# Merged output products of one batch, and moved work at both ends, in a conditioned attention kernel

**Profile.** The page is one execution under the profiler, slowest core; times in us unless marked ns, Lnnn a source line. Parts: engine busy times, 40 slices in busy tenths (PEclk is TensorE's granted clock), DMA queues, the critical chain, the costliest instruction groups (busy, mean ns, idle before and its releaser), DMA issues.

```text
span 499.4 us, 8995 instructions
## 1 busy us (share of the span) xinstructions
PE 448.7 (90%) x3570; PEld 219.0 (44%) x3570; DVE 347.2 (70%) x344; ACT 331.6 (66%) x656; POOL 89.0 (18%) x145
## 2 busy tenths in 40 slices
PE   4889917999999999999989999999999999999945
PEld 4646503444444444444444344444444443435513
DVE  6566915687888878788878678787877889940023
ACT  2212503688878778788879778787878788876530
POOL 6206692000202000001011002121212130000000
PEclk9987975699999999999999799999999999999976
DMA  7319806020335530303334214020313120000102
GB/s 218 107 39 303 156 0 254 1 65 13 66 139 179 195 69 15 71 8 89 116 106 140 51 31 110 14 65 12 66 33 89 39 69 9 16 3 14 35 18 87
DMA packets 22263, 38.84 MB, mean 78 GB/s; under 512 B 5550, under 2 KB 14254, under 8 KB 22222
## 3 DMA queue, kind: packets, MB, share of 16 engines
q1 hardware_dynamic: 20478, 37.09, 26.7%
q10 hardware_dynamic: 1744, 1.18, 0.9%
HBM read 19.92 MB, written 14.93 MB: 70 GB/s over the span
## 4 chain that ended last, share of the span: by engine, by line
PE 73%; DVE 8%; POOL 6%; issue 6%; ACT 3%; DMA 2%; SPq 1%; POOLq 0%; DVEq 0%
PE ps L860 23%; PE ps L836 16%; PE ps L818 14%; PE ps L748 13%; DVE mx L549 5%; PE ps L869 4%; ACT ob L640 2%; DMA Wr<-in_L_cond_q_weight_dram 2%; PE ps L743 1%; ACT prob L697 1%; POOL X L407 1%; POOL X L412 1%; POOL lo L429 1%; PE ps L735 1%; DVE hi L585 1%
## 5 line engine op out<-in xcount | busy, mean ns | idle before, releaser
L549 DVE TENSOR_REDUCE mx<-ps 128x2 f32<-128x1024 f32 x256 | 311.2, 1223 | 92.4 <-PE ps L836 90.9
L697 ACT ACTIVATE prob<-ps 128x512 f32<-128x512 f32 x512 | 277.1, 597 | 76.0 <-PE ps L818 69.8
L860 PE MATMUL ps<-prob,vv 128*32 128x256 f32 x2048 | 157.8, 400 | 8.4 <-ACT ob L640 7.9
L836 PE MATMUL ps<-kst,qst 48*128 48x512 f32 x512 | 127.3, 492 | 3.7 <-DVE mx L549 3.6
L818 PE MATMUL ps<-qst,kst 51*128 51x512 f32 x512 | 118.2, 444 | 1.4 <-DMA qst<-mT 1.4
L836 PEld LDWEIGHTS ps<-kst,qst 48*128 48x128 f32 x512 | 50.1, 192 | 82.3 <-issue 72.2
L860 PEld LDWEIGHTS ps<-prob,vv 128*32 128x32 f32 x2048 | 47.6, 110 | 82.6 <-issue 30.6
L818 PEld LDWEIGHTS ps<-qst,kst 51*128 51x128 f32 x512 | 61.6, 190 | 34.9 <-ACT prob L697 21.7
L439 POOL TENSOR_TENSOR mpc<-nm,zeros 128x16 bf16<-128x16 f32 x16 | 3.6, 222 | 197.0 <-DVE nm L554 197.0
L748 PE MATMUL ps<-xT,WT 128*128 128x256 f32 (+1 forms) x112 | 34.5, 433 | 0.6 <-DVE xT L527 0.4
L748 PEld LDWEIGHTS ps<-xT,WT 128*128 128x128 f32 x112 | 19.1, 189 | 12.9 <-issue 10.8
(11 more groups left out here) (72 smaller groups left out, 232.3 us busy)
## 6 DMA issues: line engine op xcount, KB each, us to landing
qst<-q_pieces SPq DMA_DIRECT2D x30, 192.0 KB, 3.6
kst<-k_pieces SPq DMA_DIRECT2D x30, 192.0 KB, 4.5
q_pieces<-hi SPq DMA_DIRECT2D x4, 1024.0 KB, 4.2
k_pieces<-hi SPq DMA_DIRECT2D x4, 1024.0 KB, 5.2
X<-in_x_dram SPq DMA_DIRECT2D x4, 512.0 KB, 8.3
q_pieces<-lo SPq DMA_DIRECT2D x4, 512.0 KB, 5.0
k_pieces<-lo SPq DMA_DIRECT2D x4, 512.0 KB, 6.1
AT<-ob SPq DMA_DIRECT2D x64, 32.0 KB
```

Source lines behind the costliest of these rows:

```text
L549: nc.vector.tensor_reduce(mx[:, p % 2, 2 * r:2 * r + 2], ps[:, bank:bank + 2], AX.X, ALU.max).then_inc(block_taken, 1)
L697: last = nc.scalar.activation(prob[:, v % 4, c, hd], ps[:, bank], ACT.Exp, scale=SCALE)
L836: last = nc.tensor.matmul(ps[:, 2 * (k % 2) + hd], qst[rows(hd, HEAD_ROWS), p % SLOTS, qt * P:(qt + 1) * P].bitcast(F32R), kst[rows(hd, HE ...
L860: last = nc.tensor.matmul(ps[row:row + VW, PV_BANK, col], vv[:, b * TB + s, 2 * (p % (HH * PG)) + hd], prob[:, v % 4, c, hd, col], start=( ...
```

**Starting point.**

| what | value |
|---|---|
| time, median of 2 runs | 501.87 us (500.24 to 503.5) |
| the profiled execution: time, span | 501.29 us, 499.4 us |
| TensorE matmul busy | 448.7 us (90%) |
| VectorE busy | 347.2 us (70%) |
| ScalarE busy | 331.6 us (66%) |
| GpSimd busy | 89.0 us (18%) |
| mean granted TensorE clock | 0.938 |

**Task.**

```python
x = x * s1                                   # one style for each batch
x = (x - mean(x)) * rsqrt(var(x) + 1e-5)
q, k = heads(x @ Wq.T * q_dc), heads(x @ Wk.T * k_dc)
skip = x @ Wv.T * v_dc * s2
att  = softmax(q @ k.T / 4) @ heads(skip)
out  = x_in + (att @ Ww.T) * w_dc + (skip @ Wu.T) * u_dc
# dc(weight, style) = rsqrt(sum((weight * style) ** 2) + 1e-8)
```

**Change tried.**

- The first batch's skip and attention products of a token tile go into one bank ("out": two terms of each, eight matmul records by the profile), in eight units beside steps 77 to 91, in place of eight "skip" and eight "att" units beside steps 73 to 103. ScalarE copies and GpSimd adds a tile once, not twice.
- GpSimd no longer normalises the second batch's tiles: it makes `drop` = -mean * rstd, and ScalarE applies it with the Identity function. The statistics stand after blocks 6 and 8, not 11 and 13. The styled weights come after the first split of the maxima, their squares on ScalarE at steps 10 to 16, and the other demodulation at step 18.
- GpSimd's `split_low` and `normalise` stand later in its list (1.2 to 1.8 and 2.0 to 4.2 steps after what they follow), and `scale_weights` one step earlier.
- From step 118 (`LAG`) on, the units use six banks, and two of the last eight tiles' first terms are made in the steps; six come after the last step.
- The last pair's output is moved by two queues (SyncE's and ScalarE's), without its sums, and multiplied in two halves.

```diff
-        rest += [("skip", t) for t in range(TB)]
-        rest += [("att", t) for t in range(TB)]
         beside = {1 + 2 * n: unit for n, unit in enumerate(rest)}
+        beside.update({77 + 2 * t: ("out", t) for t in range(TB)})
+        LAG = ALL - (BLOCKS + LEAD) // 2 + 1
...
+        FREE_BANKS = (4, 5, 6, 0, 1, 2)
+        bank_of = [ST_BANK + n % 4 if n < OPEN else ST_BANK + (n - OPEN) % ST_BANKS if n < FREED else
+                   FREE_BANKS[(n - FREED) % len(FREE_BANKS)] for n in range(len(banked))]
...
+        def last_output(eng, hd):
+            eng.wait_ge(pv_free, PAIRS)
+            rows_of = (HG - 2 + hd) * D
+            for c in range(C):
+                row = 32 * (2 * hd + c)
+                eng.dma_start(AT[rows_of:rows_of + D, G - 1, c * 512:(c + 1) * 512],
+                              ob[row:row + D, (PAIRS - 1) % 2]).then_inc(at_last[c], 16)
+            eng.wait_ge(rlast_ready, 1)
+            for c in range(C):
+                row = 32 * (2 * hd + c) + D
+                eng.dma_start(RD[rows_of:rows_of + D, (G - 1) % 2, c * 512:(c + 1) * 512],
+                              rlast[row:row + D]).then_inc(rd_last[c], 16)
...
+            def shift(k):
+                t = slice(k * TB // 2, (k + 1) * TB // 2)
+                pool.wait_ge(rstd_ready, k + 1)
+                nc.gpsimd.tensor_tensor(drop[:, t], mv[:, t, 0], rstd[:, t], ALU.mult).then_inc(drop_own, 1)
+                pool.wait_ge(drop_own, k - B + 1)
+                nc.gpsimd.tensor_tensor(drop[:, t], zeros[:, 0:TB // 2], drop[:, t], ALU.subtract).then_inc(drop_ready, 1)
             pool.wait_ge(lo_ready, 4)
-            for n in range(4):
-                style(n, W + n // B, n % B)
             style_tokens(2)
             style_tokens(3)
-            inverse_roots(2)
-            for t in range(TB, TB + TB // 2):
-                nc.gpsimd.tensor_scalar(X[:, t], X[:, t], mv[:, t, 0:1], rstd[:, t:t + 1],
-                                        ALU.subtract, ALU.mult).then_inc(xhat_ready, 1)
-            inverse_roots(3)
...
-            nc.gpsimd.memset(vv[:, TB:NT, :, D:VW], 1.0).then_inc(v_ones_ready, 1)
...
+            for k in (2, 3):
+                inverse_roots(k)
+                shift(k)
...
-            events = [(qk_step(g, m) + 1.2, "low", (g, m)) for g in range(1, G) for m in (Q, K)]
+            events = [(qk_step(g, m) + 1.8, "low", (g, m)) for g in range(1, G) for m in (Q, K)]
             events += [(block_step(BLOCKS * p + BLOCKS - 1) + 1.0, "max", p) for p in range(PAIRS)]
-            events += [(spread_step(g) + 2.0, "normalise", g) for g in range(G - 1)]
+            events += [(block_step(BLOCKS - 1) + 1.1, "style", n) for n in range(4)]
+            events += [(SQUARES_STEP + 8.0, "demodulate", None)]
+            events += [(spread_step(g) + 4.2, "normalise", g) for g in range(G - 1)]
...
-            events += [(block_step(11) + 0.1, "stats", 2), (block_step(13) + 0.1, "stats", 3)]
+            events += [(block_step(6) + 0.1, "stats", 2), (block_step(8) + 0.1, "stats", 3)]
...
-            dve.wait_ge(rd_last, 64)
-            nc.vector.tensor_tensor(AT[:, G - 1], AT[:, G - 1], RD[:, (G - 1) % 2], ALU.mult).then_inc(at_ready, 1)
+            for c in range(C):
+                dve.wait_ge(at_last[c], 32)
+                dve.wait_ge(rd_last[c], 32)
+                col = slice(c * 512, (c + 1) * 512)
+                nc.vector.tensor_tensor(AT[:, G - 1, col], AT[:, G - 1, col], RD[:, (G - 1) % 2, col],
+                                        ALU.mult).then_inc(at_ready, 1)
...
+            def norm_apply(k):
+                act.wait_ge(drop_ready, k - B + 1)
+                for t in range(k * TB // 2, (k + 1) * TB // 2):
+                    nc.scalar.activation(X[:, t], X[:, t], ACT.Identity, scale=rstd[:, t:t + 1],
+                                         bias=drop[:, t:t + 1]).then_inc(xhat_ready, 1)
...
+                if unit == ("qk", 1, Q, 3):
+                    norm_apply(2)
+                if unit == ("qk", 1, K, 1):
+                    norm_apply(3)
+                if unit[0] == "st" and unit[2:] == (0, 0) and unit[1] in range(SQUARES_STEP, SQUARES_STEP + 8, 2):
...
-                if unit[0] == "st" and unit[2:] == (0, 0) and beside.get(unit[1], unit)[0] == "wu":
-                    scale_weights(*beside[unit[1]][1:])
+                if unit[0] == "st" and unit[2:] == (0, 0) and beside.get(unit[1] + 1, unit)[0] == "wu":
+                    scale_weights(*beside[unit[1] + 1][1:])
...
-                if kind == "att":
+                if kind == "out":
+                    taken(pe, "m", 0, HH - 1)
                     pe.wait_ge(at_ready, HH)
-                    last = product(bank, [att_term(unit[1], a) for a in range(HH)])
+                    last = product(bank, skip_terms(unit[1]) + [att_term(unit[1], a) for a in range(HH)])
...
+                if v >= LAG:
+                    fill(n + 2)
+                    fill(n + 3)
+                    if turn:
+                        fill(n + 4)
+                    weigh_values(v - 1, 0)
+                    weigh_values(v - 1, 1)
...
-                if k > N_BLOCKS and tiles < TB:
...
+                if v in (LAG + 2, LAG + 4):
...
+                    first_terms(TB - 2 + (v - LAG - 2) // 2)
             weigh_values(ALL - 1, 0)
             weigh_values(ALL - 1, 1)
-            pe.wait_ge(at_ready, G)
+            pe.wait_ge(bank_taken, len(banked))
+            for i in range(TB - 2):
+                first_terms(i)
             for i in range(TB):
+                pe.wait_ge(at_ready, G + (2 * i) // TB)
                 last = last_tile(i, [att_term(TB + i, 1)], False, True)
```

More of the change, by code:

```diff
@@ L87, in cond_attention @@
         early = prob[:].rearrange("p s c h t -> p (s c h t)")
-        wsty = AT[:].rearrange("p g t -> p (g t)")[:, 0:4 * HH * H].rearrange("p (i a h) -> p i a h", i=4, a=HH)
+        wsty = vv[:, TB:TB + 4].rearrange("p i n d -> p i (n d)").rearrange("p i (a h) -> p i a h", a=HH)
         WTsq = early[:, 0:3 * HH * H].rearrange("p (w a h) -> p w a h", w=3, a=HH)
@@ L100, in cond_attention @@
         rstd = sb("rstd", [P, NT], F32)
+        drop = sb("drop", [P, NT], F32)
         minus_half = sb("minus_half", [P, 5 * G], F32)
@@ L123, in cond_attention @@
         x_styled, w_scaled = sem("x_styled"), sem("w_scaled")
+        drop_own, drop_ready = sem("drop_own"), sem("drop_ready")
         second_turned, second_copied = sem("second_turned"), sem("second_copied")
@@ L136, in cond_attention @@
         den_loaded, rec_ready, rec_stored, rd_loaded, at_ready = (
-            sem("den_loaded"), sem("rec_ready"), sem("rec_stored"), sem("rd_loaded"), sem("at_ready"))
-        rd_last, rlast_ready = sem("rd_last"), sem("rlast_ready")
+            sem("den_loaded"), sem("rec_ready"), sem("rec_stored"), [sem(f"rd_loaded{g}") for g in range(G)], sem("at_ready"))
+        rd_last, rlast_ready = [sem(f"rd_last{c}") for c in range(C)], sem("rlast_ready")
+        at_last = [sem(f"at_last{c}") for c in range(C)]
         x_again = [sem(f"x_again{b}") for b in range(B)]
@@ L150, in cond_attention @@
         TURN_AT = 6
+        SQUARES_STEP = 10
         rest = [("xt", t) for t in range(TB // 2, TB)] + [("qk", 2, m, n) for m in (Q, K) for n in range(2 * C)]
@@ L163, in cond_attention @@
             p, s = divmod(v, STEPS)
-            if s == TURN_AT and p + 1 < PAIRS:
+            if s == TURN_AT and p + 1 < PAIRS and v < LAG:
                 banked.append(("turn", p + 1))
@@ L168, in cond_attention @@
                 banked.append(beside[v])
+            if s == TURN_AT and p + 1 < PAIRS and v >= LAG:
+                banked.append(("turn", p + 1))
         index = {unit: n for n, unit in enumerate(banked)}
-        bank_of = [ST_BANK + n % 4 if n < OPEN else ST_BANK + (n - OPEN) % ST_BANKS for n in range(len(banked))]
+        FREED = index[("st", LAG, 0, 0)]
+        FREE_BANKS = (4, 5, 6, 0, 1, 2)
+        bank_of = [ST_BANK + n % 4 if n < OPEN else ST_BANK + (n - OPEN) % ST_BANKS if n < FREED else
+                   FREE_BANKS[(n - FREED) % len(FREE_BANKS)] for n in range(len(banked))]
         before = {}
@@ L270, in move_output @@
                 sp.wait_ge(pv_free, p + 1)
-                if p == 0:
-                    sp.wait_ge(squared, 2 * B * HH)
                 for hd in range(2):
@@ L300, in spread @@
                     sp.wait_ge(at_ready, g - 1)
-                sp.dma_start(RD[0:n * D, g % 2], rec_dram[h:h + n].unsqueeze(1).to_broadcast([n, D, S])).then_inc(rd_loaded, 16)
+                sp.dma_start(RD[0:n * D, g % 2], rec_dram[h:h + n].unsqueeze(1).to_broadcast([n, D, S])).then_inc(rd_loaded[g], 16)
             for m, c, split in ((Q, 0, 1), (K, 0, 2), (K, 1, 3), (Q, 1, 4)):
@@ L310, in _ @@
             events += [(STEPS * (p - 3) + 0.3, "stacks", p) for p in range(PG, PAIRS)]
-            events += [(qk_step(g, m) + 2.0, "pieces", (g, m)) for g in range(1, G) for m in (Q, K)]
```

(119 more changed lines are left out.)

2 lines of the change are left out of this document (removed).

**Effect.** The edit saved 6.0% of the run time.

| what | before | after |
|---|---|---|
| time, median | 502.91 us (10 runs, 496.91 to 506.32) | 471.22 us (11 runs, 468.38 to 477.45) |
| ratio to before | | 0.9398, 95% interval 0.9351 to 0.9445 |
| profiled execution: time, span | 501.29, 499.4 us | 476.41, 474.6 us |
| mean granted TensorE clock | 0.938 | 0.957 |

The kernel became 6.0% faster. The profiled execution after the change is one of its slow ones, 5 us above the median, at a mean clock of 0.957 where the fastest execution had 0.989; the text says where that matters.

What follows compares the result with a forecast made beforehand. TensorE was taken to bound the kernel from step 0 to step 127, with the gain at both ends. 13.7 + 3 + 10 + 2.5 - 1.5, about 27.7 us off 501.9, gave 474.3 us, range 468 to 482.

Steps and rivals of the forecast that it cites:

- Opening: Before step 0: splitting pair 0's maxima ahead of GpSimd's other work brings step 0 near 67 us, 13.7 us gained.
- the turn: At the opening, after the early split: it can come near 62.5 us, with 4.5 us from there to the scores.
- Faster early steps: After the opening's idle time, followed by a granted clock of 0.57: early steps should run faster, 3 us gained.
- Middle: Later GpSimd and ScalarE work spares short waits near the weight units, 2.5 us; squares among full ScalarE steps cost 1.5.
- the squares: Now among full steps of ScalarE: they cost 1.5 us.
- The merge of skip and attention units: In the steps: eight ScalarE copies and eight GpSimd additions saved, neither ending a TensorE wait; counted as nothing.
- End: Last steps and after: 9.4 us from moved tiles, 2.0 from last records, less 1.5 for exponentials; about 10 us.
- six tiles taken out of the steps: First terms at 1.56 us a tile move into TensorE's later idle 9.18 us and just fill it, 9.4 us.
- faster last records: After the end's idle time: the 16 last records take 4.6 us at 0.29 each, not 6.58; 2.0 us gained.
- ScalarE's exponentials pacing the steps: In the last steps: the exponentials set the pace and take back about 1.5 us.

**Why the prediction was right in its sum, and where its steps missed.**

The prediction named 474.3 us, 468 to 482; 471.2 was measured. The main cause of the gain is that TensorE's two long waits are gone: 12.2 us at the opening, where the maxima of pair 0 lay unsplit, and 9.2 us at the end, where the last pair's output is moved and divided. In the profiled executions the start up to the first transposed scores is 11.7 us shorter and the stretch from pair 15's maxima to the end 12.3, of 24.8 in all. Both waits went as forecast. That the sum of 27.7 us came so near is in part luck: in these profiles the two terms of the opening were too large by 5.3 us together and the end too small by 2.4, and the opening itself varies from one profile to the next.

- Opening, predicted 13.7 us. The wait went and the first scores moved from 80.69 to 69.03 us. The mis-sized part is the turn (TensorE's transposing of the split maxima): forecast near 62.5 us, it stands behind score block 18 in TensorE's own list and came at 65.01. And one gate was overlooked: the prediction put the delay on GpSimd's list alone. With only the split moved ahead in the kernel before, the time stayed (502.86 us, ratio 1.0068), since SyncE's list had the move of the maxima behind a store that needed a later piece of GpSimd's work; the wait was 16.0 us. With that store moved too, the ratio was 0.9821. The change moves both, so the term came out nearly right without this gate having been priced.
- Faster early steps, predicted 3 us. In the profiled execution they gave nothing: first scores to maxima of pair 1 took 20.80 us against 20.54, with a granted clock of 0.50 from 70 to 80 us, the level of 1.2 GHz. So that the long wait goes does not by itself bring the clock up. Four more kernels share all instructions of this stretch: it took 16.6 and 16.8 us in two of their profiles, at clocks of 0.75 and 0.96 from 70 to 80 us, and 20.8 and 21.0 in the other two, at 0.50. The 3 us are there in some executions and not in others, and what decides it stays open.
- Middle, predicted 2.5 - 1.5 us, measured 1.1 in all, but of larger parts. The pairs 1 to 4, where the squares now lie, took 1.5 us more, as forecast; ScalarE is busy 1.1 us more in each of the first two of these stretches, though no run moves the squares back alone. Moving the multiplication of the attention rows behind a split, and the weights' scaling one step ahead, spared more than forecast, as two stretches of low clock (0.73 and 0.59) went with the waits: pairs 8 to 10 took 52.1 us before, 48.9 in the changed kernel with its skip and attention units apart, and in the changed kernel with its units merged 47.0, against 53.5 with the two places undone. That the total came out at 1.1 is luck: 2.0 without the merge, less 1.0 for it.
- The merge of skip and attention units, predicted 0. It is the headline of the change, and no gain from it shows: with the units apart the kernel took 469.33 us (ratio 0.9403, against 0.9398), and by the row maxima of pairs 8 and 15, in one execution each, merging costs 1.0 us.
- End, predicted 9.4 + 2.0 - 1.5. The terms are six tiles taken out of the steps, faster last records, and ScalarE's exponentials pacing the steps. The steps gained 7.9, as the first and last terms say, but not by them alone: TensorE's waits for exponentials grew from 0.5 to 2.0 us, a wait of 1.8 us for the move of pair 15's maxima came in place of one of 1.15 for their split, and the clock was 0.66 from 435 to 445 us. In two other profiles with the same end, where it was 0.83 over the same ten us of work, this stretch took 28.0 us and not 29.4. Beyond the last step 4.4 came instead of 2.0. The mis-sized terms are the products behind one another: a tile took 1.56 us in the steps but 1.3 back to back, so six filled 7.8 us, not 9.4, and the last 16 records took 3.6, not 4.6: the forecast halved the 0.59 us of a group of two, but a record starts every 0.22 us, and the end of a group overlaps the next one. They start at about 467.6 us, 0.8 after the first half of the multiplication, so TensorE still sets the end. With the whole end undone the kernel took 488.82 us; with only the output's moves undone, 474.37, and 1.5 us more after the last weighing.

How the gain after the last weighing divides is from one profile each. That two queues save issue time agrees with the Trainium skill, "DMA: Bandwidth & Descriptors", section "Issuing engines are not separate DMA queues", which says that issuing from several engines saves the time to start the DMAs and no more: one queue's four issues took 2.41 us, two queues' 1.14 and 1.41 side by side.

**What to carry to other kernels.**

Where engines follow fixed lists, a late result can be gated by several lists in turn: follow it to its consumer through each queue, the one that issues the DMA too, before you price a move, and expect that opening one gate alone may give nothing, as it did here. Idle time of the limiting engine before a final chain of moves is worth filling with whatever work doesn't need the chain; price that work back to back, and count what a clock that stays up gives: here the last sixteen products took 3.6 us and not 6.6. Fewer, larger units of the same products gave no gain here; the copies and additions they spare are of ScalarE and GpSimd, and neither was the limit.

**What the runs showed of the hardware.**

The clock of the opening differs between executions of the same instructions. The changed kernel and the four made from it share all instructions up to pair 1's maxima, which came at 80.99, 85.43, 87.93, 89.83 and 90.94 us: 10 us of spread, more than the 9.1 between the changed kernel's fastest and slowest runs. A window of the changed kernel (89.83) and, below, two of the one with two places put back (80.99), the granted clock third from the right:

```profile
40.00:50.00 10.00, 10.00 (x24) 5.02 (x22) 7.03 (x17) 1.49 (x4) 1.97 (x5) 0.50 0.99 321
```

```profile
40.00:50.00 10.00, 8.99 (x38) 5.18 (x36) 9.71 (x22) 2.13 (x7) 4.58 (x9) 1.00 1.00 338
...
70.00:80.00 10.00, 10.00 (x92) 4.63 (x92) 8.67 (x8) 8.63 (x17) 0.00 (x0) 0.96 0.46 184
```

The Trainium skill, "TensorE: Matmul & The Clock Gate", section "What's actually happening", says that how many matmuls of one kernel run at the low clock at its start changes from run to run. These profiles show such a change, but later than the start: from 20 to 30 us both have a clock of 1.00. Over all executions of the changed kernel the mean clock lay between 0.957 and 0.989.

Inside busy steps short waits were followed by the low level in some cases and not in others: 1.29 us in the kernel before by 0.73 over six us that hold the wait, and 1.15 us with the old end by 0.60 over eight. But the same wait of 1.15 us in the kernel before, at 444.72 us, was followed by a clock of 1.00:

```profile
444.72 0.22 PE L811 MATMUL ps<-identb,mpc 128*48 128x128 bf16 x1 [1.15 <-POOL mpc L447]
```

```profile
444.70:452.70 8.00, 7.98 (x59) 4.18 (x63) 0.00 (x0) 4.42 (x9) 0.00 (x0) 1.00 0.02 6
```

Nor is the length of the wait what tells them apart: 0.77 us in the kernel before was followed by 0.59 over eight us, and 0.83 us in the changed kernel, at 389.29 us, by 1.00. What decides it stays open. Between the two ends with a wait of 1.15 us, the low clock went with 2.7 us more up to the end of the last weighing.
